# Sampled-score loop with its side work in another order, and one-hots of selected attention split between VectorE and ScalarE

## What was changed

- In the loop, the context groups of steps 22 and 25 move to steps 25 and 27 on TensorE and ScalarE, and the means move from step 27 to halves in steps 29 and 31.
- ScalarE makes the last packed keys (the blocks of L1154) in halves in steps 20 and 21, after the packed queries of step 20, in place of all of them in step 19. The large exponential of the decay table (L1224) moves from step 23 to step 16.
- The query rows leave the loop. They are made after it, in banks 4 and 0. ScalarE copies the high part, TensorE subtracts it in PSUM by a product with a negated identity, and ScalarE copies what is left as the low part; VectorE has no part in it any more. Nine constant matmuls go from this place, and 18 later ones become 11.
- The spread indices are written twice, to one bank for VectorE and one for ScalarE. VectorE makes five one-hot tiles, ScalarE three, as relu(1 - (row - index)^2), and each tile is signalled by itself. Half of the gather of batch 1 moves ahead of the first scores (L541), the other half between the first and the second.
- GpSimd masks the decay table before the value blocks of the second cross-attention, and one semaphore takes the place of two in the roots of the last expert layer.

The diff without most of its unchanged lines:

```diff
         PRE_ORDER = [(l, kind) for l in range(2) for kind in ("k", 0, 1)]
-        KEYS_AT, PRE_AT, QROWS_AT = (3, 11, 19), (10, 14, 18, 21, 22, 25), (26, 29)
-        COLUMNS_AT, ROWS_AT, MEAN_AT = (7, 9), (15, 17), 27
+        KEYS_AT, PRE_AT = (3, 11, 19), (10, 14, 18, 21, 25, 27)
+        COLUMNS_AT, ROWS_AT, MEAN_AT = (7, 9), (15, 17), (29, 31)
+        Q_BANK = (4, 0)
         bda = bd[:, :].rearrange("p (i j n) -> p i j n", i=4, j=4)
...
         OH = bd[:, :].rearrange("p (c n) -> p c n", c=NT)
+        DVE_CHUNKS, ACT_CHUNKS = ((0, 1, 2), (0, 1)), ((3,), (2, 3))
         OHT = big[:, 4096:8192].rearrange("p (c n) -> p c n", c=NT)
...
         w128 = lamc[:, 2:3]
+        neg_ident = sb("neg_ident", [P, P])
         sq = xn_tm[:, :, :].rearrange("p (b c) d -> p b (c d)", b=B)
...
             def q_rows(b):
+                pe.wait_ge(s("mx"), B * G * CB - 2 + b)
                 for j in range(CB):
-                    i = mm(ps[:, 6, j * P:(j + 1) * P], xnchunk(CB * b + j), w("a_q"), start=True, stop=True)
+                    i = mm(ps[:, Q_BANK[b], j * P:(j + 1) * P], xnchunk(CB * b + j), w("a_q"), start=(j == 0), stop=False,
+                           skip_group_check=True)
                 i.then_inc(s("a_qt_ps"), 1)
+            def q_residue(b):
+                pe.wait_ge(s("a_qth"), b + 1)
+                mm(ps[:, Q_BANK[b], :], neg_ident[:, :], Qh[:, b, :].bitcast(F32), start=False, stop=True,
+                   skip_group_check=True).then_inc(s("a_qt_ps"), 1)
             def a_keys(m):
...
                     groups += 1
-                elif n == MEAN_AT:
+                elif n in MEAN_AT:
+                    h = MEAN_AT.index(n)
                     pe.wait_ge(s("a_bd"), 2 * G)
                     pe.wait_ge(s("kbar"), B)
-                    for c in range(NT):
-                        i = mm(ps[:, 7, c * H:(c + 1) * H], xchunk(c, QT), kbarbd[:, c // CB, :], start=True, stop=True)
+                    for c in range(CB * h, CB * h + CB):
+                        i = mm(ps[:, 7, c * H:(c + 1) * H], xchunk(c, QT), kbarbd[:, h, :], start=True, stop=True)
                     i.then_inc(s("mean_ps"), 1)
-                elif n in QROWS_AT:
-                    b = QROWS_AT.index(n)
-                    if b == 0:
-                        pe.wait_ge(s("a_qp"), B * G)
-                        pe.wait_ge(s("pre"), 6)
-                    else:
-                        pe.wait_ge(s("a_qtl"), b)
-                    q_rows(b)
             pe.wait_ge(s("in_cst"), 16)
             pe.wait_ge(s("in_rows"), 16)
-            pe.wait_ge(s("mx"), B * G * CB - 2)
-            keep_warm(9, 5)
+            pe.wait_ge(s("filled"), 4)
+            pe.wait_ge(s("pre"), 6)
+            q_rows(0)
+            q_rows(1)
             pe.wait_ge(s("m"), 1)
-            pe.wait_ge(s("a_qtl"), B)
             for c in range(CB):
...
             i.then_inc(s("mT_ps"), 1)
+            q_residue(0)
+            q_residue(1)
             for b in range(B):
...
                 mm(ps[:, 2, 256 + b:257 + b], row("a_bv")[0:1, :], ones[0:1, 0:1], start=False, stop=True).then_inc(s("vm_ps"), 1)
-            keep_warm(18, 5)
+            keep_warm(11, 5)
             pe.wait_ge(s("ones_r"), 1)
+            pe.wait_ge(s("a_qtl"), B)
             for b in range(B):
...
                 mm(ps[:, b, :], ones_r[:, :], diag[b], start=True, stop=True).then_inc(s("ib_ps"), 1)
+                mm(ps[:, (4, 7)[b], :], ones_r[:, :], diag[b], start=True, stop=True).then_inc(s("ib_ps"), 1)
             keep_warm(10, 5)
             pe.wait_ge(s("vm"), B)
-            def selected_queries(b):
-                pe.wait_ge(s("oh"), b + 1)
-                for c in range(CB):
-                    mm(ps[:, 2 + b, :], Qh[:, b, c * P:(c + 1) * P], OH[:, CB * b + c, :], start=(c == 0), stop=False)
-                    i = mm(ps[:, 2 + b, :], Ql[:, b, c * P:(c + 1) * P], OH[:, CB * b + c, :], start=False, stop=(c == CB - 1))
-                i.then_inc(s("qs_ps"), 1)
+            def selected_queries(b, cs, first, last):
+                for c in cs:
+                    if c in DVE_CHUNKS[b]:
+                        pe.wait_ge(s("oh"), 3 * b + DVE_CHUNKS[b].index(c) + 1)
+                    else:
+                        pe.wait_ge(s("oh_act"), 2 * (b + ACT_CHUNKS[b].index(c)) + 2)
+                    mm(ps[:, 2 + b, :], Qh[:, b, c * P:(c + 1) * P], OH[:, CB * b + c, :], start=(c == first), stop=False)
+                    i = mm(ps[:, 2 + b, :], Ql[:, b, c * P:(c + 1) * P], OH[:, CB * b + c, :], start=False, stop=(c == last))
+                if c == last:
+                    i.then_inc(s("qs_ps"), 1)
             def a_output(b):
...
                     if n == 0:
-                        selected_queries(0)
+                        selected_queries(0, (0, 1, 3, 2), 0, 2)
+                        selected_queries(1, (0, 2), 0, 1)
+                    if n == 1:
+                        selected_queries(1, (3, 1), 0, 1)
                     pe.wait_ge(s("qbd"), b + 1)
-                    pe.wait_ge(s("a_exp"), n - 1) if n >= 2 else pe.wait_ge(s("oh"), n + 1)
+                    if n >= 2:
+                        pe.wait_ge(s("a_exp"), n - 1)
                     mm(ps[:, n % 2, :], Qbd[:, b, 4 * g:4 * g + 4, :].rearrange("p h n -> p (h n)"), KT[:, b, :],
                        start=True, stop=True).then_inc(s("ag_ps"), 1)
-                if n == 0:
-                    selected_queries(1)
                 m = n - 1
...
                     query_rows(m + 1)
-                elif n in KEYS_AT:
+                elif n in KEYS_AT[:2]:
                     key_blocks(1 + KEYS_AT.index(n))
...
                     next(pre)
-                elif n in QROWS_AT:
-                    b = QROWS_AT.index(n)
-                    act.wait_ge(s("a_qt_ps"), b + 1)
-                    A(Qh[:, b, :], ps[:, 6, :], ACT.Copy).then_inc(s("a_qth"), 1)
+                if n in (20, 21):
+                    key_blocks(3, (n - 20,))
                 if n == 5:
...
                     A(w128, lamc[:, 1:2], ACT.Exp, scale=float(P)).then_inc(s("tabs"), 1)
-                if n == 23:
+                if n == 16:
                     act.wait_ge(s("gap"), 1)
                     A(Wtab[:, :, :], Wtab[:, :, :], ACT.Exp, scale=-1.0).then_inc(s("wexp"), 1)
+            def q_copy(dst, b, k, sem):
+                act.wait_ge(s("a_qt_ps"), k + 1)
+                A(dst[:, b, :], ps[:, Q_BANK[b], :], ACT.Copy).then_inc(s(sem), 1)
+            act.wait_ge(s("a_qp"), B * G)
+            q_copy(Qh, 0, 0, "a_qth")
             act.wait_ge(s("mT_ps"), 1)
             A(MT[:, 0, :], ps[0:32, 6, :], ACT.Copy).then_inc(s("mT"), 1)
+            q_copy(Qh, 1, 1, "a_qth")
+            q_copy(Ql, 0, 2, "a_qtl")
+            q_copy(Ql, 1, 3, "a_qtl")
             act.wait_ge(s("in_last"), 16 * 2)
...
             A(Vmc[:, :], ps[:, 2, 256:256 + B], ACT.Copy).then_inc(s("vm"), 1)
+            def one_hot_act(b, c):
+                k = b + ACT_CHUNKS[b].index(c)
+                act.wait_ge(s("ib_ps"), 2 * b + 2)
+                A(Pa[:, k % 2, :], ps[:, (4, 7)[b], :], ACT.Square, scale=-1.0, bias=iota_pc[:, c:c + 1]).then_inc(s("oh_act"), 1)
+                act.wait_ge(s("oh_act"), 2 * k + 1)
+                A(OH[:, CB * b + c, :], Pa[:, k % 2, :], ACT.Relu, scale=-1.0, bias=ones[:, 0:1]).then_inc(s("oh_act"), 1)
+            for b in range(B):
+                for c in ACT_CHUNKS[b]:
+                    one_hot_act(b, c)
+            act.wait_ge(s("oh_act"), 6)
             def attended(b):
...
             def f_norm(c):
-                act.wait_ge(s("f_st"), c + 1)
+                act.wait_ge(s("f_st"), 2 * c + 2)
                 for e in range(FE):
...
                                 AXX, ALU.max).then_inc(s("mx"), 1)
-                if n - 2 in QROWS_AT:
-                    q = QROWS_AT.index(n - 2)
-                    dve.wait_ge(s("a_qth"), q + 1)
-                    V.tensor_tensor(Ql[:, q, :], ps[:, 6, :], Qh[:, q, :].bitcast(F32), ALU.subtract).then_inc(s("a_qtl"), 1)
             dve.wait_ge(s("in_cst"), 16)
             dve.wait_ge(s("mx"), 4 * NT)
-            dve.wait_ge(s("mean_ps"), 1)
+            dve.wait_ge(s("mean_ps"), 2)
             V.tensor_tensor(Mx[:, :, :, :], Mx[:, :, :, :],
...
             def one_hot(b, cs):
-                dve.wait_ge(s("ib_ps"), b + 1)
+                dve.wait_ge(s("ib_ps"), 2 * b + 1)
                 for c in cs:
-                    i = V.tensor_scalar(OH[:, CB * b + c, :], ps[:, b, :], iota_pc[:, c:c + 1], None, ALU.is_equal)
-                if cs[-1] == CB - 1:
-                    i.then_inc(s("oh"), 1)
+                    V.tensor_scalar(OH[:, CB * b + c, :], ps[:, b, :], iota_pc[:, c:c + 1], None,
+                                    ALU.is_equal).then_inc(s("oh"), 1)
             def query_blocks(b):
...
                                        op0=ALU.add, op1=ALU.mult).then_inc(s("qbd"), 1)
```

(17 more changed lines are left out.)

## What the kernel has to compute

```python
x = x + _L0_attn_ref(_layernorm(x), Wq, bq, Wk, bk, Wv, bv, Wo, bo, sample_idx)

def _L0_attn_ref(x, ...):
    Q, K, V = proj(Wq, bq), proj(Wk, bk), proj(Wv, bv)      # batch, head, row, 8
    K_sample = K[:, :, sample_idx, :]
    scores_sample = einsum('bhsd,bhud->bhsu', Q, K_sample) / scale
    M = scores_sample.max(-1) - scores_sample.mean(-1)
    _, top_idx = top_k(M, u)                                # 31 rows of each head
    Q_reduce = take_along_axis(Q, top_idx[..., None], axis=2)
    attn_scores = einsum('bhud,bhsd->bhus', Q_reduce, K) / scale
    context = einsum('bhus,bhsd->bhud', softmax(attn_scores), V)
    out = broadcast_to(V.mean(2, keepdims=True), (batch, H, seq_len, HD))
    out = out.at[b_idx, h_idx, top_idx].set(context)
    return out.transpose(0, 2, 1, 3).reshape(batch, seq_len, d_model) @ Wo + bo
# then cross-attention and experts of layer 0, and attention, cross-attention, experts of layer 1
```

## Baseline

| what | value |
|---|---|
| time, median of 3 (lowest to highest) | 369.97 us (369.55 to 370.48) |
| the profiled execution | 370.06 us, span 368.3 us |
| busy: PE, PEld, DVE, ACT, POOL | 335.1, 198.4, 261.0, 150.0, 65.7 us |
| mean granted TensorE clock | 0.982 of full speed |
| L1503, the maximum of the loop | 32 times, 37.3 us busy |
| L457, the scores of the loop | 64 matmuls, 22.9 us busy |

### One profiled run, no edit

How to read it: one execution, slowest core, us unless ns; L and a number is a source line. 1 busy time by engine, 2 the same in 40 slices (tenths; PEclk the granted TensorE clock), 3 DMA queues, 4 the chain that set the end, 5 groups by cost and what they waited for, 6 DMA issues and landing times.

```text
span 368.3 us, 5640 instructions
## 1 busy us (share of the span) xinstructions
PE 335.1 (91%) x2107; PEld 198.4 (54%) x2107; DVE 261.0 (71%) x684; ACT 150.0 (41%) x299; POOL 65.7 (18%) x83
## 2 busy tenths in 40 slices
PE   8878878988999999989999998999999999989991
PEld 3644756635764353345446865655553533436991
DVE  5479957897766561965986737688778525797887
ACT  0596661303532356236341033322231554269940
POOL 5207427000012500011000101000013000175311
PEclk9999969989999999999999999999999999999998
DMA  6710000000000000000000003000000000000010
GB/s 233 266 50 1 2 0 2 0 0 2 0 2 29 0 2 0 3 0 0 3 0 2 0 2 115 2 2 3 0 2 0 0 2 2 1 1 0 3 30 28
DMA packets 5230, 7.25 MB, mean 20 GB/s; under 512 B 1363, under 2 KB 4051, under 8 KB 5075
## 3 DMA queue, kind: packets, MB, share of 16 engines
q1 hardware_dynamic: 5203, 6.89, 5.5%
HBM read 6.36 MB, written 0.52 MB: 19 GB/s over the span
## 4 chain that ended last, share of the span: by engine, by line
PE 61%; DVE 15%; ACT 3%; issue 2%; POOL 1%; DVEq 0%; ACTq 0%
PE ps L624 4%; PE ps L785 4%; PE ps L787 4%; PE ps L810 4%; PE ps L1030 3%; PE ps L605 3%; PE ps L637 3%; PE ps L330 3%; PE ps L878 3%; PE ps L902 2%; PE ps L1005 2%; PE ps L644 2%; PE ps L541 2%; PE ps L1023 2%; DVE st L1434 2%
## 5 line engine op out<-in xcount | busy, mean ns | idle before, releaser
L330 PE MATMUL ps<-half 128*128 128x512 bf16 x163 | 45.4, 410 | 1.1 <-POOL xnT L2007 1.1
L1503 DVE TENSOR_REDUCE Mx<-ps 128x4 f32<-128x1024 f32 x32 | 37.3, 1218 | 10.7 <-PE ps L457 10.7
L1973 POOL TENSOR_TENSOR rstd<-veps,half 128x4 f32<-128x4 f32 x10 | 10.3, 1028 | 174.1 <-DVE veps L1442 174.1
L1590 DVE TENSOR_REDUCE mxp<-ps 128x8 f32<-128x616 f32 x32 | 24.7, 797 | 13.5 <-PE ps L605 13.5
L330 PEld LDWEIGHTS ps<-half 128*128 128x128 bf16 x163 | 16.9, 109 | 22.8 <-issue 11.8
L1100 ACT ACTIVATE xnT<-ps 128x512 f32<-128x512 f32 x12 | 7.2, 597 | 46.4 <-PE ps L336 46.4
L457 PE MATMUL ps<-bd,Qp 128*128 128x512 f32 x64 | 22.9, 452 | 3.0 <-DVE Mx L1503 2.0
L605 PE MATMUL ps<-Kbd,Qh_f 32*128 32x308 f32 x128 | 22.1, 456 | 0.8 <-DVE mxp L1590 0.6
L624 PE MATMUL ps<-Qh_f,Kbd 32*103 32x512 f32 x96 | 22.3, 624 | 0.3
L1816 DVE TENSOR_TENSOR big<-ps,Wtab 128x512 f32<-128x512 f32 x32 | 19.8, 681 | 1.2 <-PE ps L878 1.2
L1284 ACT ACTIVATE aux<-ps 103x512 f32<-103x512 f32 x32 | 16.8, 599 | 9.1 <-PE ps L625 9.1
(11 more groups left out here) (341 smaller groups left out, 731.2 us busy)
## 6 DMA issues: line engine op xcount, KB each, us to landing
wm_sb<-wm_dram SPq DMA_DIRECT2D x1, 1728.0 KB, 7.5
wm_sb<-w_dram SPq DMA_DIRECT2D x2, 512.0 KB, 4.1
cst<-consts_dram SPq DMA_DIRECT2D x1, 576.0 KB, 5.1
x_tm<-x_dram SPq DMA_DIRECT2D x2, 256.0 KB, 3.3
rowsb<-rows_dram SPq DMA_DIRECT2D x1, 512.0 KB, 6.0
wb_sb<-wb_dram SPq DMA_DIRECT2D x1, 512.0 KB
wr_sb<-wr_dram SPq DMA_DIRECT2D x1, 320.0 KB, 6.8
wa_sb<-wa_dram SPq DMA_DIRECT2D x1, 256.0 KB, 3.5
```

Source lines behind the costliest of these rows:

```text
L330: mm(ps[:, bank, 0:cols], const16[:, 0:P], const16[:, 0:cols], start=True, stop=True)
L1503: V.tensor_reduce(Mx[:, j, b, 4 * g:4 * g + 4], ps[:, pair:pair + 2, :].rearrange("p v (h n) -> p (v h) n", n=NS), AXX, ALU.max).then_inc( ...
L1590: V.tensor_reduce(mxp[:, b, j, 64 * u:64 * u + 64:HD].rearrange("p (v h) -> p v h", v=2), ps[:, bank:bank + 2, 0:4 * NC].rearrange("p v (h ...
```

## Expected

The loop's second half was taken as bound by the engines' hand-over, not their rates. About 7.0 us there and 0.8 us in the gather sum to 7.8 us: 369.97 - 7.8, about 362.2 us, range 360.0 to 364.8 us.

## On the chip

Change in run time: -2.7%.

| | before | after |
|---|---|---|
| time, median of 4 | 370.23 us (369.55 to 371.41) | 359.94 us (359.61 to 361.28) |
| ratio, 95% interval | | 0.9729 (0.9695 to 0.9763) |
| span of the profiled execution | 368.3 us | 358.0 us |
| mean granted TensorE clock in it | 0.982 | 0.995 |

L1503 of before is L1540 now, L457 is L468, L330 is L333, L523 and L524 are L535 and L536, L541 is L559.

What follows compares the result with a forecast made beforehand.

Steps and rivals of the forecast that it cites:

- the start of the gather: Selected attention: gather starts only when the ten constant matmuls end, 3.81 us, so earlier one-hots alone gain little.
- the moved half: Gather of batch 1, half ahead of first scores: four products of about 0.23 us fewer before second scores, about 0.8 us.
- The loop: Sampled-score loop, second half: fewer waits, no low-part subtractions, query rows run under other work; together about 7.0 us.
- a wait of 1 us left near step 26: Loop: one wait of some 1 us stays, as the second half of the blocks delays step 24's packed queries.
- 1.2 us of subtractions: Loop, VectorE: the two low-part subtractions go, 1.4 us, of which 1.2 us in the chain.
- a hand-over between ScalarE and TensorE in program order: Loop: TensorE's side work stands behind ScalarE's 3.03 us of key blocks, then 1.59 us of context keys, making VectorE wait.
- The query rows were to run for nothing: Behind the loop: query rows run under the last maxima and the top-31 search; counted within the 7.0 us.
- The way to the other side: ScalarE's longer list and residue products delay the index spread, loop waits return at moved groups: 371.5 us; chance slower 0.02.

Runs made afterwards that it cites:

- two with eleven: Changed kernel with one signal for the four one-hots of batch 0: all eight one-hots on VectorE, 360.66 us; one-hots on both engines, 360.23 us.
- a variant with eleven: Changed kernel with all eight one-hots on VectorE and one signal for the four of batch 0; 360.66 us, ratio 0.9751.

## Looking back

### Why the time came out below the forecast

The main cause is the sampled-score loop. VectorE, whose maxima bound it, waited 6.8 us for scores in its second half and waits 0.5 us now; with the two low-part subtractions gone as well, the subtraction of the means, at the loop's end, starts 7.7 us earlier. Of the 10.3 us in all, another 1.4 us come from a shorter way from the indices to the gather, and 0.9 us from the half of the gather of batch 1 that moved. The forecast was 7.8 us of gain and 362.2 us; the measured time is 359.94 us. Of the 2.5 us of gain that were not forecast 0.7 us lie in the loop, 1.4 us at the start of the gather, 0.1 us in the moved half and 0.3 us in a place that no step named.

- The loop was forecast at 7.0 us: 5.8 of the 6.8 us of waits, with a wait of 1 us left near step 26, and 1.2 us of subtractions. The place of that wait was right; it is 0.5 us long, and the loop gave 7.7 us. Its source was told too simply, as a hand-over between ScalarE and TensorE in program order. With the old order of the side work put back into the changed kernel it took 363.28 us, 3.3 us more, and only two of the six waits came back, 3.4 us together. The four others, with the subtractions, went with the query rows and their split, and with the means in halves; no run separates these.
- What the prediction did not name is that some 1.4 us of the 6.8 us of waits was the clock. In the kernel before TensorE ran at 0.50, the 1.2 GHz level, from 49 to 52 us, and the two longest waits took 2.31 and 2.08 us. With four more constant matmuls behind the loop, which changes nothing in it, the clock was 1.00 at these steps, and the waits took 1.57 and 1.37 us; there it fell later, and the last wait of the loop took 1.89 us in place of 0.58. The three traces with the old order of the side work have such a stretch in the loop, the five with the new order have none. So this part of the gain came with the waits that the change took away, but it was not in the prediction's mechanism.
- The query rows were to run for nothing under the last maxima and the top-31 search. They did: the search began and ended at the same 7.7 us of gain.
- The forecast for the moved half of the gather was 0.8 us, four products of about 0.23 us, which would be 0.92 us. It gave 0.93 us (from 9.07 to 10.00 us).
- The step that failed is the start of the gather. The prediction took the ten constant matmuls ahead of it as a fixed 3.81 us, so that earlier one-hots would gain little. Those 3.81 us were ten matmuls of 512 columns at the 1.2 GHz level; at the full clock they are 2.33 us. Behind a standstill of 1.48 us the granted clock of the kernel before fell to 0.56 in this stretch; behind 0.72 us in the changed kernel it was 1.00. With four more constant matmuls in the kernel before, which shorten the standstill to 0.60 us, the ten took 2.33 us in the trace, and all ten executions had a mean clock of 0.990 or 0.991, as only six of 19 had without them. That speaks for the standstill as the cause. It does not show it to be the whole cause: a mean does not say where the clock fell, and in the loop the same standstill of 2.24 us was followed by 0.50 in one trace and by 1.00 in another.
- The clock alone did not give the 1.4 us. In the kernel before with the standstill shortened, TensorE then waited 0.94 us for four one-hots with one signal, and the gather came 5.03 us behind the first diagonal of indices, against 5.37 us in the kernel before. In the changed kernel it is 3.98 us. So about 0.3 us is the clock by itself, and 1.05 us needs the clock and the earlier one-hots together; each hides the other's worth.
- It is not ScalarE's part that made the one-hots early enough. With all eight on VectorE, each with its own signal, it is 3.98 us as well, and the kernel took 360.48 us, its executions between 359.67 and 361.05 us. With the tiles shared but one signal for the four of batch 0, TensorE went on right behind the constant matmuls too, 3.11 us after the spread. With neither, it took 360.46 to 361.13 us at a clock of 0.994 to 0.996, against 359.72 to 360.24 us at 0.992 to 0.994 with the tiles shared, on the same chip; the trace of the former, in which the clock had fallen ahead of the spread, leaves the size open.
- The way to the other side, ScalarE's longer list delaying the spread, did not come: the spread starts 0.83 us behind the first diagonal, as before.

Part of the measured difference is which executions the clock disturbed. The kernel before took 368.63 to 369.30 us at a mean clock of 0.990 to 0.991, and 369.12 to 371.76 us below that; three of the four executions of the changed kernel took 359.61 to 359.98 us at 0.994 or 0.995, one 361.28 us at 0.991. Between the best of each the difference is about 9 us, between the medians about 10 us.

The Trainium skill, page "TensorE: Matmul & The Clock Gate", section "Part 1: The HAM clock gate (the "warmup" mystery)", says that the granted ratio has two levels, half and full, and that one and the same kernel shows different numbers of slow matmuls from execution to execution. The traces agree: a stretch lies at 0.50 or 1.00 or is crossed by a change, and the mean clock of the kernel before ranges from 0.976 to 0.991.

Two things stay open. One is what makes the clock fall, in some executions, already in the constant matmuls ahead of the spread. It did so in three traces of variants of the changed kernel, one with seven such matmuls and two with eleven, behind stretches in which TensorE was busy for 6.7 to 6.8 of 7.2 to 7.5 us; in the changed kernel itself it was busy for 6.7 of 7.3 us there, and the clock stayed full. The other is 0.35 us of the span's gain that arise in the second cross-attention, where VectorE's addition of the output starts 0.1 us behind the reciprocal ahead of it, and 0.4 us before; nothing in the diff acts there, and no run was made on it.

### What to carry to other kernels

Where an engine in the middle (here ScalarE) serves two others in program order, look in the waits for the step in which both stand behind its longest piece; putting the short piece that is waited for first, and halving the long one, was worth 3.3 us without removing any work, some of it because the clock no longer fell there. A block of matmuls that looks like a fixed price should be priced at the clock that its stretch was granted: ten that took 3.81 us took 2.33 us at the full clock. A wait is priced the same way: two of 4.4 us together were 2.9 us where the clock had not fallen. When two things end at about the same time ahead of a third, test each with the other still there and with the other gone, since either may look worthless alone.

### What the runs showed of the hardware that had not been expected

The clock fell in a stretch of constant matmuls without a pause right ahead of it (0.50 from 66.2 to 69.4 us in the changed kernel with seven of them). Matmuls on constants can then be in the way of what they precede: in a variant with eleven, 2.55 us at the full clock, the ten that its trace has took 4.01 us, and the spread of the indices, which elsewhere starts 0.83 us behind the first diagonal, started 1.73 us behind it.

One and the same standstill of TensorE, 2.24 us in the loop, was followed by the 1.2 GHz level in the kernel before (0.50 from 48 to 49 us) and by the full clock in the kernel before with four more constant matmuls behind the loop (1.00 from 46 to 55 us).
